# Other positions for the steps of a second stage, and fewer unread products: 8 x 512 tokens on one core

### Which function is being tuned?

```python
x = L0_attn_x                                    # (8, 512, 128)
# 1. attention over 16 heads of 64, scores scaled by a gate that is zero outside the best 32 tokens
dots = einsum('bhid,bhjd->bhij', q, k) * SCALE
gate = sigmoid(top-32 of a small MLP over q.mean(heads), -1e9 elsewhere)
attn = softmax(dots * (gate[:, None, :, None] * gate[:, None, None, :]))
x = layernorm(x + (attn @ v) @ w_out.T + b_out)
# 2. causal attention over 16 heads of 8, then 8 experts, the best two of each token
x = x + mla(rmsnorm(x, g1))      # q @ Wq, c = h @ Wdkv, k = c @ Wuk, v = c @ Wuv, causal softmax, @ Wo
x = x + moe(rmsnorm(x, g2))      # combine[t, e] * (silu(t @ w1[e]) @ w2[e]), summed over e
x = layernorm(x)
```

### What was edited?

Every table of places gets other numbers; no step is added or taken away but unread products, of which 47 stand in the list in place of 78. No instruction of another step changes. `TURN_PITCH`, the distance between the four groups' key and query transposes of batch 0, goes from 2.88 to 4.595 slots; `LAST_UNIT_AT`, the hidden and down steps of the last batch, spans 14.5 to 40.3 in place of 16.1 to 40.0.

```diff
 WEIGHT_AT = [
-    0.05, 0.111, 0.05, -0.012, 0.127, -0.005,
+    0.119, 0.221, 0.072, 0.24, 0.28, -0.005,
 ]
 SCORE_AT = [
-    0.265, 0.42, 0.27, 0.368, 0.147, 0.286,
+    0.252, 0.253, 0.291, 0.122, 0.11, 0.17,
 ]
 MAXIMUM_AT = [
-    0.05, 0.225, 0.606, 0.143, 0.278, 0.458,
+    0.136, 0.262, 0.313, 0.024, 0.036, 0.41,
 ]
 UNIT_AT = [
-    13.971, 14.646, 16.264, 17.289, 17.95, 19.017, 20.049, 20.858, 21.472, 22.641, 23.98, 24.694, 26.008,
-    26.503, 27.335, 28.805, 29.944, 31.144, 32.032, 32.487, 34.287, 34.612, 35.958, 36.974,
+    14.428, 15.189, 16.201, 16.563, 18.006, 19.11, 19.76, 21.122, 21.415, 22.41, 23.411, 25.156, 25.801, 27.017,
+    27.752, 28.622, 30.085, 30.437, 31.626, 32.583, 34.347, 34.373, 35.7, 37.527,
 ]
...
 LAST_UNIT_AT = [
-    16.128, 16.251, 16.797, 18.753, 19.164, 21.659, 23.12, 22.192, 23.181, 25.718, 26.279, 27.11, 29.036, 29.65,
-    29.831, 30.686, 32.154, 32.617, 33.513, 33.844, 35.246, 36.924, 39.795, 39.973,
+    14.514, 16.54, 16.885, 17.198, 19.391, 22.02, 24.075, 20.184, 24.614, 26.084, 27.624, 29.359, 30.505,
+    32.466, 32.818, 33.558, 34.087, 36.003, 36.17, 37.968, 38.378, 38.515, 39.686, 40.272,
 ]
...
 SELECT_AT = [
-    2.737, 4.355, 5.301, 5.811,
+    1.285, 3.639, 5.368, 5.527,
 ]
 VALUE_AT = [
-    3.868, 6.972, 7.498, 7.543,
+    3.646, 6.954, 7.445, 7.505,
 ]
 OF_GROUP = {
-    "shift": -4.079, "values": -10.468,
+    "shift": -4.477, "values": -16.24,
 }
 TURNED = {
-    "keys": -11.296, "queries": -13.644,
+    "keys": -15.053, "queries": -13.068,
 }
-TURN_PITCH = 2.88
+TURN_PITCH = 4.595
...
 OF_LAST = {
...
-    ("project", 0): 30.878, ("statistics", 0): 31.369, ("moments", 0): 30.408, ("root", 0): 30.526,
-    ("scale", 0): 34.59, ("residuals", 0): 32.139, ("tokensT", 0): 34.766, ("split", 0): 35.209,
+    ("project", 0): 30.151, ("statistics", 0): 30.329, ("moments", 0): 31.098, ("root", 0): 32.24,
+    ("scale", 0): 32.557, ("residuals", 0): 31.012, ("tokensT", 0): 34.558, ("split", 0): 36.502,
...
```

More of the change, by code:

```diff
@@ L689 @@
 }
 OF_FIRST = {
-    ("qkv", 0): -29.903, ("parts", 0): -30.517, ("qkv", 1): -28.462, ("parts", 1): -30.37, ("qkv", 2): -27.595,
-    ("parts", 2): -26.977, ("qkv", 3): -26.475, ("parts", 3): -26.394,
+    ("qkv", 0): -31.034, ("parts", 0): -31.117, ("qkv", 1): -28.46, ("parts", 1): -30.282, ("qkv", 2): -25.73,
+    ("parts", 2): -23.989, ("qkv", 3): -23.181, ("parts", 3): -22.487,
 }
 OF_SECOND = {
-    ("next", 0): -28.148, ("nextT", 0): -23.706, ("raw", 0): -21.678, ("raw", 1): -20.18, ("raw", 2): -18.204,
@@ L700 @@
[L700 removed]
+    ("next", 0): -30.258, ("nextT", 0): -24.715, ("raw", 0): -21.478, ("raw", 1): -20.862, ("raw", 2): -20.472,
+    ("store", 0): -21.209, ("stack", 0): -18.954,
 }
 OF_LAST = {
[L705 to L707 removed]
@@ L710 @@
+    ("norm", 0): 66.099, ("norm root", 0): 69.304, ("result", 0): 69.397,
 }
 NORMAL = {
-    "apply": -0.106, "deviations": 0.822, "variances": 2.033, "first root": 2.58, "offset": 3,
-    "normalize": 3.057,
+    "apply": -0.16, "deviations": 0.083, "variances": 1.421, "first root": 1.266, "offset": 2.597,
+    "normalize": 3.604,
 }
 EARLY = {
-    0: -41.227, 1: -25.635,
+    0: -41.058, 1: -19.504,
 }
 NORMALIZE_EARLY = {
-    0: 9.315, 1: -1.569,
+    0: 9.267, 1: -7.715,
 }
 NORMAL_FROM = {
-    2: 2.509, 3: 14.51, 4: 22.758, 5: 52.739, 6: 57.68, 7: 93.983,
+    2: 2.45, 3: 14.707, 4: 23.092, 5: 52.611, 6: 57.594, 7: 91.328,
@@ L728 @@
 }
 OTHER_HALF = {
-    ("half parts", 0): -40.765, ("half parts", 1): -40.124, ("half parts", 2): -10.614,
-    ("half parts", 3): -7.85, ("half parts", 4): -6.516, ("half parts", 5): -0.42, ("half scores", 0): 5.539,
-    ("half scores", 1): 6.378, ("half exponentials", 0): 6.19, ("half sums", 0): 9.31,
-    ("half weights", 0): 10.449, ("half turned", 0): 13.549, ("half turned", 1): 13.565,
-    ("half outputs", 0): 17.92, ("half outputs", 1): 18.309, ("half delta", 0): 19.62,
+    ("half parts", 0): -42.925, ("half parts", 1): -40.531, ("half parts", 2): -8.903,
@@ L737 @@
+    ("half parts", 3): -7.137, ("half parts", 4): -5.665, ("half parts", 5): -0.477, ("half scores", 0): 5.483,
+    ("half scores", 1): 6.711, ("half exponentials", 0): 8.644, ("half sums", 0): 10.006,
+    ("half weights", 0): 10.294, ("half turned", 0): 13.384, ("half turned", 1): 14.522,
+    ("half outputs", 0): 15.622, ("half outputs", 1): 19.02, ("half delta", 0): 20.06,
 }
 UNREAD_AT = [
[6 rows of a table removed]
-]
-OFFSET_EARLY = -9.382
-ROWS_FROM = -9.109
-ROWS_PITCH = 2.364
[4 rows of a table added]
+]
+OFFSET_EARLY = -8.66
+ROWS_FROM = -11.356
```

37 lines of the change are left out of this document (18 added, 19 removed), and 10 rows, old and new, of the table UNREAD_AT.

### What does the profiler show before the change?

How to read it: one execution, slowest core, us unless ns; L and a number is a source line. 1 busy time by engine, 2 the same in 40 slices (tenths; PEclk the granted TensorE clock), 3 DMA queues, 4 the chain that set the end, 5 groups by cost and what they waited for, 6 DMA issues and landing times.

```text
span 654.8 us, 13670 instructions
## 1 busy us (share of the span) xinstructions
PE 621.5 (95%) x4724; PEld 402.2 (61%) x4745; DVE 518.9 (79%) x1859; ACT 376.1 (57%) x628; POOL 252.8 (39%) x320
## 2 busy tenths in 40 slices
PE   7999997998899999999999999999999999999986
PEld 3576634463456665666666666666666666666775
DVE  2756888757678899798998899979988988874566
ACT  3663646365555575565576557665657566665443
POOL 8030334212423355234524452445333534444432
PEclk9999989598779998899999999999999999999999
DMA  8700006003300330034003400340033000000000
GB/s 307 222 14 22 2 34 164 2 2 125 73 2 29 101 70 2 1 115 99 3 2 115 98 3 2 114 99 3 2 125 90 1 19 3 3 2 16 3 16 17
DMA packets 25271, 34.68 MB, mean 53 GB/s; under 512 B 7850, under 2 KB 14451, under 8 KB 24947
## 3 DMA queue, kind: packets, MB, share of 16 engines
q1 hardware_dynamic: 24450, 33.80, 17.8%
q10 hardware_dynamic: 752, 0.01, 0.1%
HBM read 20.17 MB, written 13.11 MB: 51 GB/s over the span
## 4 chain that ended last, share of the span: by engine, by line
PE 61%; DVE 17%; issue 5%; ACT 5%; SPq 1%; DMA 1%; POOL 1%; DVEq 0%; ACTq 0%; POOLq 0%
PE turn L1195 12%; PE turn L1187 12%; PE psV L1251 9%; PE psW L1239 8%; DVE psS L1468 6%; PE psS L1221 5%; PE turn L1137 2%; ACT prob L1375 2%; DVE late L1532 2%; PE turn L1080 2%; PE turn L1157 2%; DVE late L1561 1%; PE turn L1168 1%; DVE top L1468 1%; DVE shift L1478 1%
## 5 line engine op out<-in xcount | busy, mean ns | idle before, releaser
L1375 ACT ACTIVATE prob<-psW 128x1024 f32<-128x1024 f32 (+1 forms) x192 | 182.8, 952 | 138.7 <-PE psW L1239 137.7
L1468 DVE CUSTOM_DVE_ANT_0 psS<-psS,maskb 128x128 f32<-128x128 f32 (+1 forms) x498 | 231.8, 517 | 34.1 <-PE psS L1221 32.0
L1038 POOL TENSOR_SCALAR_AFFINE_SELECT prob<-prob 128x512 f32<-128x512 f32 x128 | 82.6, 653 | 248.2 <-ACT prob L1375 248.2
L1195 PE MATMUL turn<-wexp,late 128*128 128x128 f32 x1016 | 129.9, 282 | 0.6 <-DVE late L1532 0.4
L1195 PEld LDWEIGHTS turn<-wexp,late 128*128 128x128 f32 x1016 | 120.0, 193 | 12.6 <-issue 8.9
L1221 PE MATMUL psS<-kT,qT 24*128 24x256 f32 (+1 forms) x498 | 112.8, 418 | 5.8 <-DVE top L1468 3.5
L1337 ACT ACTIVATE late<-turn 128x512 f32<-128x512 f32 x128 | 76.3, 596 | 50.1 <-PE turn L1187 45.8
L1239 PE MATMUL psW<-qT,kT 26*128 26x256 f32 (+2 forms) x512 | 97.0, 414 | 8.4 <-ACT prob L1375 6.4
L1532 DVE SCALAR_TENSOR_TENSOR late<-late,turn 128x512 f32<-128x512 f32 x128 | 86.8, 684 | 21.2 <-ACT late L1337 20.3
L1251 PE MATMUL psV<-prob,va 128*32 128x512 f32 (+3 forms) x1024 | 95.2, 469 | 0.7 <-issue 0.7
L1239 PEld LDWEIGHTS psW<-qT,kT 26*128 26x128 f32 x512 | 45.5, 192 | 82.0 <-issue 42.8
(11 more groups left out here) (282 smaller groups left out, 748.1 us busy)
## 6 DMA issues: line engine op xcount, KB each, us to landing
kT<-stackk SPq DMA_DIRECT2D x28, 192.0 KB
qT<-stackq SPq DMA_DIRECT2D x28, 192.0 KB
qT<-shiftT SPq DMA_DIRECT2D x256, 2.0 KB
stackk<-ks SPq DMA_DIRECT2D x7, 512.0 KB, 3.2
stackq<-qs SPq DMA_DIRECT2D x7, 512.0 KB, 4.2
prob<-in_xT SPq DMA_DIRECT2D x4, 512.0 KB, 6.6
X<-in_x SPq DMA_DIRECT2D x1, 2048.0 KB, 15.5
out<-late SPq DMA_DIRECT2D x8, 256.0 KB, 2.4
```

Source lines behind the costliest of these rows:

```text
L1038: pool.affine_select(out=blk, in_=blk, compare_op=ALU.is_ge, fill=0.0, base=0, pattern=[[0, 4], [1, P]], channel_multiplier=-1).then_inc(s ...
L1195: last = mm(into[:, D * c:D * c + D], hid[:, n % 2, k, P * c:P * c + P], wexp2[:, n, k, :], start=(k == 0), stop=(k == 1))
L1375: A(into, src, ACT.Exp).then_inc(s["exp_ready"], 1)
L1468: last = V.tensor_tensor_reduce(at, at, maskb[:, T - P * (c + 1):T], 1.0, BIG, ALU.add, ALU.max, top[:, u % 2, c, 2 * p + j:2 * p + j + 1])
```

### How long did it take before?

| | us |
|---|---|
| median of 3 runs (lowest, highest) | 653.31 (649.31, 656.43) |
| the profiled execution | 656.79 |
| its span, first to last instruction | 654.8 |
| its mean granted TensorE clock | 0.954 |
| TensorE, VectorE, ScalarE, GpSimd busy | 621.5, 518.9, 376.1, 252.8 |

### What happened to the run time?

The kernel now needs 2.8% less time.

The changed kernel takes 634.61 us (median of 4 runs, 630.51 to 635.72), the kernel before beside it 652.11 (median of 4, 649.31 to 656.43). The ratio is 0.9715, its 95% interval 0.9643 to 0.9786: faster. The profiled execution of after took 635.24 us, its span 633.3; that of before took 656.79, so the two profiles differ by 21.6 us where the medians differ by 17.5: the profiled execution of before is slower than all four of its runs here. The prediction had 639 us in a range of 627 to 651. The total came out; the parts of it did less well.

What follows compares the result with a forecast made beforehand. TensorE's stream was taken to bound the middle, VectorE close behind, and latencies with a low clock the early part. -10 - 3 - 1.7 = -14.7 us on a 653.3 median gave 638.6, say 639 us; range 627 to 651.

Steps and rivals of the forecast that it cites:

- Part 1: TensorE's order in batches 2 to 6: its stream gets shorter, 2.0 us a batch, -10 us over five batches.
- the price of a pair: Weight and score step as neighbours on TensorE save 0.42 us; four new pairs save 1.7 us a batch.
- Slots 3 and 7 give what they save: Of the four slots with new pairs, 3 and 7 gain in full, 16 and 17 a part.
- The second term: Values steps followed by a row-tiled step, 3 a batch in place of 6, at 0.22 us each: 0.7 us.
- Part 2: The second stage's first part and the unread products, 31 of 78 removed: -3 us, bounds -8 and +20.
- 31/78 of this is 3.9 us: Share of the last-ending chain's 9.8 us over unread products that removing 31 of them saves.
- rival B: Fewer fillers at 86 to 190 us lower the clock, 0.4 us lost per us: up to +20, 661 us; chance 0.11.
- The +1.0 for half parts 0: Half parts 0 before apply 0, at the head of the chain to the first queries: eight products more, +1.0 us.
- Part 3: The last batch: slots 0 to 13 -1.2, residual sum -0.8, down 1 before hidden 4 +0.3; sum -1.7 us.
- this edit: Last batch's residual sum ahead of the root, off the path: about -1.2, partly given back by a tanh, taken as -0.8.
- A: VectorE bounds the middle, which gives near 0 to 1 us a batch: 648 us; chance 0.18.
- C: All arrives: 2.4 to 3.1 us a batch and no low-clock stretch in batch 2: -25, 628 us; chance 0.15.

Runs made afterwards that it cites:

- e6: The kernel before with the 47 unread products at the places of after in place of its 78: 656.19 us, ratio 1.0077 to the kernel before.

### Why was the prediction right, and where it wasn't?

**Part 1: size right, cause right in part.** -2.0 us a batch was forecast and 1.95 measured. The stretches with the four pairs gained 0.4 + 0.5 + 0.9 = 1.8 us, where the prediction had 1.7, and taking two of them apart again cost 0.9. So the price of a pair, 0.42, held. What failed is that a pair pays by itself. "Slots 3 and 7 give what they save" was right for slot 7 alone: in slots 3 and 16 the step between covered a wait for the maxima, and the pairs alone brought nothing. The pair needs the new order on VectorE too. The rows that were read for it were those of slots 5 to 7, which hold no such wait.

The second term, 0.7 us for three changes of kind fewer, was wrong, and the trace of before shows it. It compared a values step of 384 columns in front of a weight step with two steps of 256 and 128 columns in front of a down step. The same step of 384 columns takes 0.78 us from its start to the next step's in front of a weight step (430.62 to 431.40) and 0.79 in front of a down step:

```profile
446.17 0.85 PE L1251 MATMUL psV<-prob,va 128*32 128x384 f32 x8
446.96 2.05 PE L1195 MATMUL turn<-wexp,late 128*128 128x128 f32 x16
```

The step of 512 columns takes 1.00 us in front of a weight step in before and 0.99 to 1.00 in front of a hidden step in after. The change of kind has no price here. In its place came the 0.9 us of slots 11 to 14, a wait of score products for maxima in slot 14 that is gone and that the prediction hadn't seen, and 0.6 were lost in other slots. That the sum met the forecast was luck by that much. The places of the attention's and the experts' steps work as one set; how much each table carries stays open, since each mixture stalls for reasons of its own.

**Part 2: the terms failed.** It had -3; the head and batches 0 and 1 gave 3.0 + 0.4 - 9.1 = -5.7. "31/78 of this is 3.9 us" left out what the clock takes back; its price stood with rival B alone. Both exchanges of the products gave nothing in all. By the estimate above the 31 products may cost 4 us in the kernel after and 1 to 2 in the kernel before, and the low clock that comes with fewer of them takes 5 to 6. In e6 both can be seen: from apply 0 to the first weight step it takes 28.3 us where before took 30.1, and batch 0 then takes 66.3 in place of 62.3, with 28 us at the lower level in place of 20. The +1.0 for half parts 0 was right (1.06). What the part missed was larger than anything in it. Batches 1 and 2 gained 15.1 us, and the normalization's places carry 10.5 of it by the profiles (6.6 + 3.9), in part through the clock. The prediction compared queues step by step for the steady part and did not ask, for the early one, what each ScalarE step waits for and who stands behind it. 2.0 us were lost again at the shift, which it hadn't priced either.

**Part 3: right in sum, not in its steps.** The last stretch gained 2.0 us against 1.7. Slots 0 to 13 of batch 7 gained 1.8 (forecast 1.2), slots 14 to 22 lost 0.4. The residual sum is off the path as said: from the root to tokensT it was 3.76 us and is 2.61.

```profile
589.95 1.28 POOL L1030 TENSOR_TENSOR late<-X,late 128x512 f32<-128x512 f32 x1 [1.01 <-DVE late L1492]
591.99 0.23 POOL L1019 TENSOR_SCALAR me<-ms 128x4 f32<-128x4 f32 x1 [0.77 <-ACT late L1346]
```

But the root itself comes 0.7 us later behind the projection (4.05 us from 587.94, where it was 3.33 from 607.99), since it waits for ScalarE's squares, and these now begin at 590.64, directly behind a tanh of 590.15 that before stood behind the squares. So this edit gave 0.4 where 0.8 was taken. tokensT comes 1.0 us earlier in the batch (74.4 us behind its first weight step, not 75.4), and another 1.0 was gained behind it.

**The rivals.** A (VectorE the bound) would have left the middle at 64 us; it is at 61.5, but VectorE's part is larger than the forecast had it: it decides in slots 3, 14 and 16. B (slower by the clock) had the sign right: in either kernel fewer fillers came with more low clock (24, 41 and 68 us in the kernel after, and a lower mean clock in the kernel before), and its 0.4 us per us was near the 0.3 of the runs. It did not decide, since after has less low clock than before from 50 to 300 us, 41 us in place of 58. C came true in half: the low stretch of batch 2 is gone, and of the 6.0 us gained there some 4 are what lies above the other batches' gain; the stream gave 1.95 a batch, not 2.4 to 3.1.

So the forecast of -14.7 and the measured -17.5 agree by misses that partly cancel: 3.9 us expected from the unread products that never came in sum, some 11 us from the normalization that it hadn't seen, and 3 us lost at the head.

### What carries over to other kernels?

When a producer moves in an in-order queue, move its readers on the other engines with it, and check whom each reader now stands in front of: here four steps moved without their readers cost 23 us, and the places of one group of normalization steps, a ScalarE step behind an exponential among them, were worth 11. A step that stands between two others is only a cost if the second could start by then: look in the timeline when its bank comes free before pricing the neighbourhood, in every slot that changes. A sum of waits alone doesn't tell: 8.7 and 1.9 us of them went with the same period. To price a change of kind, compare the same step in front of both kinds. Filler products cost time and give clock; here the two nearly balanced, and a comparison that changes both prices neither. The spread of one kernel's runs over their mean clock does.

### What did the hardware show that was not expected?

Two VectorE instructions on 16 columns of SBUF took 1.21 and 1.19 us in place of 0.18 and 0.19 while GpSimd added 512 columns, and ended with its additions. It isn't special to the head: in every batch of the middle of before two of the eight, or one, take 0.8 to 1.2 us beside GpSimd's `add` (L1049), in after two take 0.9 to 1.2 and two more 0.4 to 0.5 beside an addition or a `select`; the eight take 2.1 to 3.1 us a batch in before and 3.7 to 3.9 in after. So here after is the worse one, by 0.8 us in batch 5. Maxima, which read psS in PSUM and the mask, kept their mean (0.71 us at 512 columns) beside such additions and away from them. The Trainium skill (SBUF — State Buffer, Who interferes with whom) says that a VectorE instruction with two SBUF inputs contends with a GpSimd instruction that reads SBUF, that one in a two-port mode contends with GpSimd too, and that the shared ports are an exclusive lock. The trace agrees: the lengthened ones read and write SBUF alone, the second from two SBUF operands, and each was held until one addition's end rather than slowed in proportion. Whether the first, with one SBUF input, is in a two-port mode, no row shows.
